# Top-k cross attention: the exponential moved between two marking pieces, with a new order of work

### What does this kernel compute?

```python
def _topk_cross_attn(h, ctx, w_q, b_q, w_kv, b_kv, w_co, b_co):
    B, L, _ = h.shape                      # 2, 1024
    Lc = ctx.shape[1]                      # 77
    q = (h @ w_q + b_q).reshape(B, L, H, D)
    kv = (ctx @ w_kv + b_kv).reshape(B, Lc, 2, H, D)
    k, v = (kv[:, :, 0], kv[:, :, 1])
    scores = jnp.einsum('bqhd,bkhd->bhqk', q, k) / jnp.sqrt(jnp.float32(D)).astype(h.dtype)
    top_s, top_i = jax.lax.top_k(scores, TOPK)          # TOPK = 16 of 77
    attn = jax.nn.softmax(top_s, axis=-1)
    v_bh = jnp.transpose(v, (0, 2, 1, 3))
    vg = jnp.take_along_axis(v_bh[:, :, None, :, :], top_i[..., None], axis=3)
    o = jnp.einsum('bhqk,bhqkd->bqhd', attn, vg).reshape(B, L, C)
    return o @ w_co + b_co
```

### What does the change do?

The marking step is cut in two. After its first half, GpSimd subtracts the row maximum from all scores (one instruction in place of three), and ScalarE takes the exponential of all 77, while VectorE does the second half. A new VectorE step, tk_mask, then multiplies the exponentials by (S3 <= GONE * 0.9), which is 1 for the chosen sixteen and 0 elsewhere. S3 now comes free after tk_mask, where it came free after GpSimd's arguments. The ranks and reaches of the scheduler are replaced by new values, so the order on every engine differs through the whole program. (The match_replace of the first half still reads TS; GpSimd's subtraction waits for it.)

```diff
 RANK = dict(
-    init=(11.3, -2.7, -2.7, 9.3),
+    init=(9.3, 10.7, 9.3, 11.3),
...
-    tk=(-0.5, -1.5, -4.5, 5.5),
-    tk_s=(1.3, 11.7, -9.2, 1.3),
-    win_f=(-1.3, -9.3, -6.3, 1.7),
-    win_s=(4.7, 5.7, 6.7, -4.3),
+    tk=(10.1, 0.1, -12, 9.9),
+    tk_s=(-0.5, 6.1, -9.2, -5.2),
+    win_f=(-6, -12, -4, 0),
+    win_s=(10.5, 8.5, 7.5, 6.5),
 )
-REACH = dict(PE=0.0, ACT=0.2, DVE=0.1, POOL=0.1, SP=0.2)
-DELAY = (7.5, 40)
+REACH = dict(PE=0.0, ACT=0.0, DVE=0.05, POOL=0.0, SP=0.2)
+DELAY = (7.5, 100)
...
-LATER = (-1, -12.5, -40, -19.5)
+LATER = (-7, -6.5, -5, -40)
...
-                s = yield do("tk_mark", [("DVE", 5.95)], after=[k, s3_last], counts=["tk_n"], of=k, s3=s3, s3_last=s3_last)
-                p.spawn(topk_rest(st, key, g, unit, k, s), rank_of("tk_s", st.l, st.b, st.blks[0]))
+                half = yield do("tk_half", [("DVE", 2.95)], after=[k, s3_last], counts=["half_n"], of=k, s3=s3, s3_last=s3_last)
+                p.spawn(topk_rest(st, key, g, unit, k, half), rank_of("tk_s", st.l, st.b, st.blks[0]))
+                s = yield do("tk_mark", [("DVE", 2.95)], after=[half], counts=["tk_n"], of=k, half=half)
+                p.raise_flag(key + ("marked", g.n, hp), s)
...
-        s = yield do("tk_args", [("POOL", 5.23)], after=[mark], counts=["tkarg_n"], of=k, mark=mark)
-        p.give("S3", mark.s3, s)
+        s = yield do("tk_shift", [("POOL", 1.37)], after=[half], counts=["tkarg_n"], of=k, half=half)
         e = yield do("tk_exp", [("ACT", 0.605)], after=[s], counts=["tkexp_n"], of=k, arg=s, fn="exp")
+        mark = yield ("flag", key + ("marked", g.n, k.hp))
+        e = yield do("tk_mask", [("DVE", 0.75)], after=[e, mark], counts=["tkmask_n"], of=k, e=e, mark=mark)
+        p.give("S3", half.s3, e)
...
                 elif s.kind == "tk_turn":
-                    pe.wait_ge(tk_exp, s.e.tkexp_n + 1)
+                    pe.wait_ge(tk_masked, s.e.tkmask_n + 1)
...
+                elif s.kind == "tk_mask":
+                    k = s.of
+                    dve.wait_ge(tk_sel, s.mark.tk_n + 1)
+                    dve.wait_ge(tk_exp, s.e.tkexp_n + 1)
+                    v.scalar_tensor_tensor(out=TS[:, k.ts], in0=S3[:], scalar=GONE * 0.9, in1=TS[:, k.ts], op0=ALU.is_le, op1=ALU.mult)\
+                        .then_inc(tk_masked, 1)
...
-                elif s.kind == "tk_args":
+                elif s.kind == "tk_shift":
                     k = s.of
-                    pool.wait_ge(tk_sel, s.mark.tk_n + 1)
-                    link(g_.tensor_scalar(S3[:], S3[:], GONE * 0.9, -1.0e30, ALU.is_gt, ALU.mult))
+                    pool.wait_ge(tk_half, s.half.half_n + 1)
                     m = M8[:, k.ts, :, 0:1].broadcast_to([P, 8, CTX])
-                    link(g_.tensor_tensor(out=TS[:, k.ts], in0=TS[:, k.ts], in1=m, op=ALU.subtract))
-                    g_.tensor_tensor(out=TS[:, k.ts], in0=TS[:, k.ts], in1=S3[:], op=ALU.add).then_inc(tk_arg, 1)
+                    g_.tensor_tensor(out=TS[:, k.ts], in0=TS[:, k.ts], in1=m, op=ALU.subtract).then_inc(tk_arg, 1)
                     pool.wait_ge(tk_arg, s.tkarg_n + 1)
```

More of the change, by code:

```diff
@@ L283 @@
 RANK = dict(
-    init=(11.3, -2.7, -2.7, 9.3),
[L285 to L295, removed]
-    tk=(-0.5, -1.5, -4.5, 5.5),
-    tk_s=(1.3, 11.7, -9.2, 1.3),
-    win_f=(-1.3, -9.3, -6.3, 1.7),
-    win_s=(4.7, 5.7, 6.7, -4.3),
-)
-REACH = dict(PE=0.0, ACT=0.2, DVE=0.1, POOL=0.1, SP=0.2)
-DELAY = (7.5, 40)
-SECOND = dict(init=-19, mod=-9, prep=-5, out=6, ctx=-10, load=-12, cross_f=6,
-              cross_s=11, mlp=-20, self_f=2, self_pv=6, self_s=-9, tk=12, tk_s=-12,
-              win_f=-1, win_s=24)
-LATER = (-1, -12.5, -40, -19.5)
+    init=(9.3, 10.7, 9.3, 11.3),
+    mod=(2.1, -3, 3.8, 5.8),
+    prep=(4.6, -12, -4, 4.6),
+    out=(-3, -12, -12, -12),
+    ctx=(3.1, 20, 5.1, 7.1),
+    load=(20, -1.2, 0.8, -3.2),
+    cross_f=(11.3, 6.1, 5.7, 3.1),
+    cross_s=(6.3, -1.1, -4.2, 1.0),
+    mlp=(9.0, 8.0, 4.0, -1.4),
+    self_f=(-12, 18.8, -12, 11.8),
+    self_pv=(15, 24, 7.1, 24),
+    self_s=(-9.8, 8.2, -5.8, 8.2),
+    tk=(10.1, 0.1, -12, 9.9),
+    tk_s=(-0.5, 6.1, -9.2, -5.2),
+    win_f=(-6, -12, -4, 0),
+    win_s=(10.5, 8.5, 7.5, 6.5),
+)
+REACH = dict(PE=0.0, ACT=0.0, DVE=0.05, POOL=0.0, SP=0.2)
+DELAY = (7.5, 100)
+SECOND = dict(init=-15, mod=-9, prep=-4, out=4, ctx=-24, load=-14, cross_f=7,
+              cross_s=13, mlp=-3, self_f=-3, self_pv=24, self_s=-8, tk=-5, tk_s=-20,
+              win_f=-19, win_s=4)
+LATER = (-7, -6.5, -5, -40)
 FILL_ONE = 0.11
@@ L752, in topk_units, with topk_rest @@
                 s3, s3_last, _ = yield ("get", "S3")
-                s = yield do("tk_mark", [("DVE", 5.95)], after=[k, s3_last], counts=["tk_n"], of=k, s3=s3, s3_last=s3_last)
-                p.spawn(topk_rest(st, key, g, unit, k, s), rank_of("tk_s", st.l, st.b, st.blks[0]))
+                half = yield do("tk_half", [("DVE", 2.95)], after=[k, s3_last], counts=["half_n"], of=k, s3=s3, s3_last=s3_last)
+                p.spawn(topk_rest(st, key, g, unit, k, half), rank_of("tk_s", st.l, st.b, st.blks[0]))
+                s = yield do("tk_mark", [("DVE", 2.95)], after=[half], counts=["tk_n"], of=k, half=half)
+                p.raise_flag(key + ("marked", g.n, hp), s)
             p.give("Q", g.q, k)
-    def topk_rest(st, key, g, unit, k, mark):
-        s = yield do("tk_args", [("POOL", 5.23)], after=[mark], counts=["tkarg_n"], of=k, mark=mark)
-        p.give("S3", mark.s3, s)
+    def topk_rest(st, key, g, unit, k, half):
+        s = yield do("tk_shift", [("POOL", 1.37)], after=[half], counts=["tkarg_n"], of=k, half=half)
         e = yield do("tk_exp", [("ACT", 0.605)], after=[s], counts=["tkexp_n"], of=k, arg=s, fn="exp")
+        mark = yield ("flag", key + ("marked", g.n, k.hp))
+        e = yield do("tk_mask", [("DVE", 0.75)], after=[e, mark], counts=["tkmask_n"], of=k, e=e, mark=mark)
+        p.give("S3", half.s3, e)
         places = yield ("many", "PT", 2, 2 if unit.scores else 4)
@@ L1008, in blocks_kernel @@
         pool_g = sem("gated_weights_and_biases")
-        tk_sel, tk_arg, tk_exp = sem("top_k_marked"), sem("top_k_arguments"), sem("top_k_exps")
+        tk_half, tk_sel = sem("top_k_first_half"), sem("top_k_marked")
+        tk_arg, tk_exp, tk_masked = sem("top_k_arguments"), sem("top_k_exps"), sem("top_k_masked")
         stats_ready, root_ready = sem("statistics_ready"), sem("inverse_roots_ready")
@@ L1752, in _ @@
                     v.tensor_copy(TS[:, s.ts], ps[:, :, 0:CTX]).then_inc(a_evac, 1)
-                elif s.kind == "tk_mark":
+                elif s.kind == "tk_half":
                     k = s.of
@@ L1759, in _ @@
                     if s.s3_last is not None:
-                        dve.wait_ge(tk_arg, s.s3_last.tkarg_n + 1)
+                        dve.wait_ge(tk_masked, s.s3_last.tkmask_n + 1)
                     for i in range(8):
                         last = v.match_replace(S3[:, i, :], M8[:, k.ts, i, :], TS[:, k.ts, i, :], GONE)
-                    link(last)
+                    last.then_inc(tk_half, 1)
+                elif s.kind == "tk_mark":
+                    dve.wait_ge(tk_half, s.half.half_n + 1)
                     for i in range(8):
@@ L1769, in _ @@
                     last.then_inc(tk_sel, 1)
-                    dve.wait_ge(tk_sel, s.tk_n + 1)
+                elif s.kind == "tk_mask":
[4 more added lines that the diff above has]
+                        .then_inc(tk_masked, 1)
                 elif s.kind == "recip":
```

### Where does the old version spend its time?

How to read it: one execution, slowest core, us unless ns; L and a number is a source line. 1 busy time by engine, 2 the same in 40 slices (tenths; PEclk the granted TensorE clock), 3 DMA queues, 4 the chain that set the end, 5 groups by cost and what they waited for, 6 DMA issues and landing times.

```text
span 2925.9 us, 47617 instructions
## 1 busy us (share of the span) xinstructions
PE 2736.6 (94%) x15077; PEld 1352.8 (46%) x15133; DVE 1884.0 (64%) x4177; ACT 1415.4 (48%) x2575; POOL 711.6 (24%) x1063
## 2 busy tenths in 40 slices
PE   8999999999989998999988898899899998999899
PEld 5344344335535324334455566666554423224456
DVE  6977387643565874866354688668966784885620
ACT  4454635574455683566644343323123584775431
POOL 2100001131331111231134455443411010112420
PEclk9999999999999999999999999999999999999899
DMA  6233023323542312332166526421501322113621
GB/s 212 59 110 116 29 71 100 102 77 92 169 147 53 116 49 72 94 109 70 50 194 181 147 83 191 126 83 61 164 23 33 101 63 56 45 53 111 182 89 38
DMA packets 268152, 286.78 MB, mean 98 GB/s; under 512 B 70665, under 2 KB 207243, under 8 KB 267275
## 3 DMA queue, kind: packets, MB, share of 16 engines
q1 hardware_dynamic: 256651, 282.28, 32.8%
q0 software_dynamic: 11264, 1.46, 0.3%
HBM read 167.43 MB, written 114.72 MB: 96 GB/s over the span
## 4 chain that ended last, share of the span: by engine, by line
PE 69%; DVE 12%; issue 7%; DMA 6%; POOL 3%; SPq 2%; ACT 1%; DVEq 0%; ACTq 0%; POOLq 0%
PE ring_c L1457 12%; PE ring_b L1424 12%; PE ring_a L1380 10%; PE ring_b L1480 7%; PE ring_a L1492 7%; PE ring_b L1423 3%; PE ring_a L1469 3%; PE ring_b L1337 3%; DVE row_max L1743 2%; PE ring_a L1480 2%; DMA q_ring<-neg_max_parts 2%; PE ring_b L1451 1%; PE ring_b L1412 1%; DVE topk_marks L1768 1%; DVE topk_marks L1762 1%
## 5 line engine op out<-in xcount | busy, mean ns | idle before, releaser
L1565 ACT ACTIVATE probs<-ring_b 128x512 f32<-128x512 f32 (+1 forms) x1728 | 918.0, 600 | 414.1 <-PE ring_b L1424 352.2
L1743 DVE TENSOR_REDUCE row_max<-ring_a 128x1 f32<-128x1024 f32 x512 | 601.8, 1216 | 156.3 <-PE ring_a L1380 154.8
L1424 PE MATMUL ring_b<-q_ring,k_ring 100*128 100x512 bf16 x1536 | 525.5, 380 | 15.6 <-ACT probs L1565 2.8
L1380 PE MATMUL ring_a<-k_ring,q_ring 96*128 96x512 bf16 x1536 | 448.3, 382 | 30.5 <-DVE row_max L1743 15.9
L1457 PE MATMUL ring_c<-probs,v_and_ones 128*17 128x512 f32 x3072 | 403.0, 600 | 1.5 <-ACT probs L1565 0.9
L1856 POOL CAST neg_max_parts<-neg_max 16x128 bf16<-16x128 f32 x112 | 34.8, 310 | 1329.6 <-ACT neg_max L1559 1133.5
L1740 DVE CUSTOM_DVE_ANT_0 w_mlp<-ring_a,w_mlp 128x1024 bf16<-128x1024 f32 x256 | 302.0, 1221 | 62.6 <-PE ring_a L1380 61.8
L1424 PEld LDWEIGHTS ring_b<-q_ring,k_ring 100*128 100x128 bf16 x1536 | 145.0, 97 | 346.3 <-issue 236.1
L1380 PEld LDWEIGHTS ring_a<-k_ring,q_ring 96*128 96x128 bf16 x1536 | 134.7, 98 | 256.5 <-issue 159.8
L1480 PE MATMUL ring_b<-h_feat,w_mlp 128*128 128x512 f32 x512 | 233.1, 601 | 9.5 <-issue 9.0
L1787 DVE TENSOR_TENSOR x_tok<-x_tok,ring_a 128x512 f32<-128x512 f32 x96 | 65.5, 684 | 255.9 <-PE ring_a L1492 161.8
(11 more groups left out here) (144 smaller groups left out, 3503.9 us busy)
## 6 DMA issues: line engine op xcount, KB each, us to landing
q_ring<-scr_q SPq DMA_DIRECT2D x128, 384.0 KB, 4.3
scr_q<-split SPq DMA_DIRECT2D x64, 384.0 KB, 2.9
k_ring<-scr_k SPq DMA_DIRECT2D x64, 384.0 KB, 5.4
scr_q<-split SPq DMA_DIRECT2D x64, 256.0 KB, 3.1
scr_out<-out_stage SPq DMA_DIRECT2D x128, 128.0 KB, 2.4
scr_out<-out_stage SPq DMA_DIRECT2D x64, 256.0 KB, 3.0
h_feat<-scr_out SPq DMA_DIRECT2D x56, 256.0 KB
reciprocals<-scr_recip SPq DMA_DIRECT2D x56, 256.0 KB
```

Of the source, the lines that this page charges most:

```text
L1380: last = mm(ps[:, half * BLOCK:(half + 1) * BLOCK], q[0:PARTS, h, t * P:(t + 1) * P], k_view(g)[0:PARTS, h, half * BLOCK:(half + 1) * BLOC ...
L1424: last = mm(ps[:, :], k_view(g)[0:ROWS, h, s.kt * P:(s.kt + 1) * P], q[0:ROWS, h, q0:q0 + BLOCK], start=not g.masked, stop=True)
L1565: f(PT[0:n, s.pt, :], ps[0:n, :], ACT.Exp, **kw).then_inc(b_evac, 1)
L1743: v.tensor_reduce(NM[:, s.nm, s.u:s.u + 1], ps, AX.X, ALU.max).then_inc(a_evac, 1)
```

### How long did it take before?

| | before |
|---|---|
| time, median of 3 runs | 2931.4 us (2920.4 to 2933.7) |
| profiled execution, its own time / its span | 2928.1 / 2925.9 us |
| TensorE matmuls busy | 2736.6 us (94%) |
| of that, filler matmuls (lines 1284 and 1288) | 240.4 us |
| VectorE busy | 1884.0 us (64%) |
| ScalarE busy | 1415.4 us (48%) |
| GpSimd busy | 711.6 us (24%) |
| top-k marking, first to last start on VectorE | 1652 to 2172 us |
| in 1640 to 2190: TensorE busy / fillers in it | 494.6 / 104.5 us |
| in 1640 to 2190: VectorE busy | 416.6 us |
| granted TensorE clock, mean | 0.976 |

### What was expected?

TensorE was taken to set the time, lacking work for some 430 us. The sum 2931 - 40 - 10 + 13, with the rest spent on order, gave about 2900, shaded to 2904 us; range 2868 to 2938.

### What happened to the run time?

New time over old: 0.9953, so close to no change.

| | before | after |
|---|---|---|
| time, median of 8 executions each | 2929.9 us | 2916.65 us |
| ratio after / before, with 95% interval | | 0.9953 (0.9936 to 0.9970) |
| span of the profiled execution | 2925.9 us | 2915.0 us |
| TensorE busy | 2736.6 us | 2728.5 us |
| VectorE busy | 1884.0 us | 1893.7 us |

The change gains 13 us, 0.47% (0.30% to 0.64%). One of the eight executions of the kernel after took 12,539 us and is left out of the ratio (the median in the table is of all eight). The last marks start some 54 us earlier, and the end only 11 us earlier.

The account below looks back on a forecast made before the run.

Parts of the forecast that it names:

- the shorter chain: Top-k, end of marking to transposes: 5.4 us less per pair, 173 us if all exposed; a quarter of 160 us credited, 40 us.
- TensorE bounds it; lack of work is what can be won: Whole span: TensorE's matmuls are busy for 94%, fillers 240 us of that, so it lacks work for some 430 us.
- S3 would come free sooner: Top-k pairs: S3 is free after 0.8 us, not 5.5 us, so the next pair's first half waits less.
- Less GpSimd work returns VectorE time: VectorE beside GpSimd's sum: an instruction took 1.86 us, usually about 0.7; less GpSimd work returns perhaps 10 us.
- The mask, 32 x 0.8 us, half of it paid: VectorE in top-k: 25 us more work, counting in full only where VectorE is saturated, about half: 13 us.
- The order, minus 0 to 10 us: New order elsewhere in the program: no row prices it; given minus 0 to 10 us and a wide range.
- The way to the slower side: Saturated parts: masks and marks ahead of needed row maxima and evictions, 25 us paid, gaps 10 more, about 2955; slower 0.15.
- faster by over 0.5%: Whole kernel: time falls by over 0.5%, chance 0.65; within 0.5% had 0.2, slower 0.15.

### Why was the prediction right in direction and too large in size?

**The main cause.** The gain belongs to the order and the code as a fitted pair, not to the shorter chain. The new code with the old ranks took 1.0079 of before and the new ranks with the old code 1.0056, both slower; together they took 0.9953. A fitted order without any change of code took 0.9966 and 0.9972. What of the code's own worth is left at a fitted order can't be told from the scatter of orders: the new code against the old was 0.9940 in one pair of fitted orders and 1.0026 in the other. Where in the program the 13 us were won stays open. In the two profiled executions TensorE lacks work (idle or only fillers) for the same 379.7 us, and 8.3 of the 10.9 us of span come from needed matmuls that ran at the half clock for 109.0 us in place of 125.5; but over more executions the mean granted clock of the kernel after (0.975) is no higher than that of before (0.977).

**TensorE bounds it; lack of work is what can be won: right.** With the order held, most of the time moved in idle and fillers: -15 of -17 us when the mask was cut to 4 of its 616 columns, +111 of +154 us when the three GpSimd instructions were put back behind the marking. Between the profiled executions of before and after the lack of work did not move.

**The shorter chain, credited with a quarter of the 160 us that TensorE lacked in the top-k stretch, 40 us: the step that failed.** The marks did finish 54 us earlier. But from the first to the last start of marking TensorE lacked work for 140 us before and 140 us after; only 380 us of matmuls fell into the stretch before and 341 us now, the rest was done outside it, and the end came only 11 us earlier. The wait that TensorE is recorded to have had at the transposes was 14.1 us before, on the exponential, and 15.3 us after, on the mask. The prediction called this wait small and credited 40 us all the same. That S3 would come free sooner was right, and gave little too: VectorE's wait for it, 16.3 us before, is gone, and at the mask it now waits 14.3 us for the exponential. With the old ranks and the new code the marks finished 31 us earlier and the kernel was 0.8% slower. The chain has no price of its own apart from the order: the whole change of code was worth -1.0% with one set of ranks, which is near the -37 us that the prediction's terms for it add up to, and +0.8% with the other.

**Less GpSimd work returns VectorE time, 10 us: the busy time came back, a little more of it.** VectorE's busy time rose by 9.7 us with masks of 25.3 us in it, so 15.6 us came back; between the old and the new code at fitted orders it was 16.5 us in both pairs. With the new order held and the three GpSimd instructions put back it rose by 8.3 us. That the kernel's time gained as much is not shown. One VectorE instruction took 1.86 us beside the last of the three GpSimd instructions, the sum; the median of its 42 is 0.69 us in both kernels, and in the top-k stretch no long one is left. The Trainium skill, SBUF — State Buffer, section "SBUF: two separate sides", says that a VectorE instruction with two SBUF inputs and a GpSimd instruction that reads SBUF take turns at one pair of ports, the later one waiting out the earlier; by that rule the trace agrees: the 1.86 us instruction has two SBUF inputs, began 0.54 us after the GpSimd sum and ended 0.55 us after it.

**The mask, 32 x 0.8 us, half of it paid, 13 us: right in length, the price not resolved.** It takes 0.79 us. With it cut to 4 columns, the same order took 0.9979 of the kernel after, 6 us, uncertain by 8; the profiled spans of the two are 17 us apart.

**The order, minus 0 to 10 us and no row to price it: the size was right and the way was not seen.** It was set down as small change beside the chain. But it can't be priced apart from the code: the new ranks alone cost 0.6%, and two fitted orders of the same new code lay 0.9% apart. Part of that is the clock: those two had a mean granted clock of 0.980 and 0.971, over 4 and 11 executions.

**The way to the slower side was real, its reason only in part.** The prediction named an order whose masks and marks hold up row maxima and evictions that TensorE needs, about 2955 us. With the ranks not fitted to the code the kernel took 2944 us, and TensorE's largest wait on row maxima was 22.2 us where it was 15.9 before. The mask itself held TensorE up for 11.6 us, less than the 15.3 us in the faster kernel after.

**The sum.** 27 us forecast, 13 us measured (0.47%, interval 0.30% to 0.64%, so "faster by over 0.5%", which had the chance of 0.65, is as good as missed). The four terms, 2931 - 40 - 10 + 13, make 2894; the steps to 2900 and 2904 add time for an order that was given minus 0 to 10 us, so their sign contradicts the term. That this brought the forecast nearer is luck, and that 2916.65 us lies in the range of 2868 to 2938 owes much to its width, since the largest term had no source.

### What carries over to other kernels?

Where a kernel's order is found by a search, a change of code and a new order come together, and only the four combinations tell them apart; compare the new code against the old code with a freshly fitted order, more than one of each, since two orders of nearly equal planned length differed by 0.9% here. A stage that ends early is not yet a gain: look whether the bottleneck engine's idle and filler time in it went down, or only other work moved out of it. Before crediting a saved wait, look up how long the bottleneck engine waited there (14 us here, where 40 were credited). And a split of one profiled execution says little about a difference of 0.5% when the granted clock alone moves the kernel by as much from one execution to the next.

### What did the runs show of the hardware?

- The granted clock differs between executions of one kernel, and the time with it. Of 43 executions of the kernel before, the two at 0.982 took 2915.7 and 2917.9 us, the two at 0.973 took 2931.4 and 2937.8 us.
- The clock is also in part a trait of the kernel. The new code's two fitted orders, of nearly the same planned length, had mean clocks of 0.978 to 0.981 (4 executions) and 0.969 to 0.974 (11). In the profiled ones 90 and 135 us of matmuls ran at half clock; half the difference is 23 of the 30 us between their spans.
- Stretches at half clock recur at nearly the same places. Before and the new code with the ranks of before share TensorE's order up to about 1600 us; there their first stretches begin at 66, 786, 834, 967, 1137 and at 66, 787, 834, 978, 1138 us, 48 and 41 us long in sum up to 1600 us. That the order decides this is not shown: the kernel after has another order and also begins stretches at 67, 788, 839, 982 and 1143 us, with one more at 528; and with its order held and the mask cut to 4 columns, those at 528 and 788 are missing. The kernel after, this one and the one with its order and the GpSimd instructions put back have 72, 61 and 61 us of stretches there.
- Half a clock costs half the time of the matmuls in it. With half of the last column of the table taken off the matmul column, all ten kernels lie between 2478 and 2491 us, though their matmul time spreads from 2529 to 2579. The Trainium skill, TensorE: Matmul & The Clock Gate, section "Terms", puts the penalty at the throttled time times the share of the clock that is missing; by that rule the trace agrees, for the part of that time in which matmuls ran, and single matmuls show it too: output projections that touch such a stretch took 626 ns, the rest 382.
